# A recurrent state accumulated in PSUM instead of on VectorE, and output transposes placed at the end of their group

## The diff under test

The sum of the old state and the new product is formed in PSUM: a second product of the identity with the old state follows the first into the same bank, and ScalarE copies the sum back to S. Before, VectorE added the product to S. In the same edit the transposes of ofin and the copies to ofm, which were put off to the middle of the next group, are issued at the end of their own group.

```diff
-            pend_ofin = []
...
-                    for fn in pend_ofin:
-                        fn()
-                    pend_ofin.clear()
...
                         B.op("tensor", lambda e, pk=pk, pp=pp: e.matmul(
                             pp[:, :], sl["ktm"][pk["i"]][:, :],
-                            ubd[pk["i"]][:, :], start=True, stop=True),
+                            ubd[pk["i"]][:, :], start=True, stop=False),
                             reads=(f"ktm{i_}", f"ubd{i_}"), banks=(bknP,))
-                        B.op("vector", lambda e, pk=pk, pp=pp: e.tensor_add(
-                            pk["Sq"][:, :], pp[:, :], pk["Sq"][:, :]),
-                            reads=(pk["Sqn"],), banks=(bknP,),
-                            writes=(pk["Sqn"],))
+                        B.op("tensor", lambda e, pk=pk, pp=pp: e.matmul(
+                            pp[:, :], ident[:, :], pk["Sq"][:, :],
+                            start=False, stop=True),
+                            reads=(pk["Sqn"], "ident"), banks=(bknP,))
+                        B.op("scalar", lambda e, pk=pk, pp=pp: e.copy(
+                            pk["Sq"][:, :], pp[:, :]),
+                            banks=(bknP,), writes=(pk["Sqn"],))
                     for pk in pks:
                         i_ = pk["i"]
-                        def _ofin(pk=pk, c4=c4, i_=i_):
-                            B.op("tensor", lambda e, pk=pk: e.transpose(
-                                pk["pb"][:, pk["bo"] + 128:pk["bo"] + 256],
-                                sl["ofin"][pk["i"]][:, :],
-                                ident[:, :]),
-                                reads=(f"ofin{i_}", "ident"), banks=(pk["bkB"],))
-                            B.op("scalar", lambda e, pk=pk, c4=c4: e.copy(
-                                ofm[:, pk["q"] * ST + c4 * 128:pk["q"] * ST + c4 * 128 + 128],
-                                pk["pb"][:, pk["bo"] + 128:pk["bo"] + 256]),
-                                banks=(pk["bkB"],), writes=(f"ofm{pk['q']}_{c4}",))
-                        pend_ofin.append(_ofin)
-
-            for fn in pend_ofin:
-                fn()
-            pend_ofin.clear()
+                        B.op("tensor", lambda e, pk=pk: e.transpose(
+                            pk["pb"][:, pk["bo"] + 128:pk["bo"] + 256], sl["ofin"][pk["i"]][:, :],
+                            ident[:, :]),
+                            reads=(f"ofin{i_}", "ident"), banks=(pk["bkB"],))
+                        B.op("scalar", lambda e, pk=pk, c4=c4: e.copy(
+                            ofm[:, pk["q"] * ST + c4 * 128:pk["q"] * ST + c4 * 128 + 128],
+                            pk["pb"][:, pk["bo"] + 128:pk["bo"] + 256]),
+                            banks=(pk["bkB"],), writes=(f"ofm{pk['q']}_{c4}",))
```

## The program it belongs to

```python
def step(S, inp):
    qi, ki, ui, wi = inp
    attn_i = jnp.where(tri_incl, qi @ jnp.swapaxes(ki, -1, -2), 0.0)
    ui = ui - wi @ S
    oi = qi @ S + attn_i @ ui
    S = S + jnp.swapaxes(ki, -1, -2) @ ui
    return (S, oi)
...
o = g * o + (1.0 - g) * v_token
o = o * lax.rsqrt(jnp.mean(o * o, axis=-1, keepdims=True) + EPS) * o_norm_w
o = o.reshape(b, l, H * DV) @ o_w
```

## The kernel as it stood

| | before |
|---|---|
| time, median of 2 runs | 10,839.5 us (10,777.67 to 10,901.33) |
| the profiled execution: its time | 10,859.8 us |
| its span on the slowest core | 10,858.3 us (cores: 10,763.0 to 10,858.3) |
| TensorE matmul busy | 6,229.4 us (57%) |
| VectorE busy | 4,864.5 us (45%) |
| ScalarE busy | 3,772.8 us (35%) |
| GpSimd busy | 307.6 us (3%) |
| chain that ended last, by engine | TensorE 47%, VectorE 22%, issue 12%, ScalarE 12%, DMA 5% |

### Profiler output for the unedited kernel

One profiled execution on the slowest core, in us unless ns is written; L12 is line 12 of the kernel. 1 busy time (PEld: TensorE's weight loads), 2 busy tenths in 40 slices (PEclk: granted clock), 3 DMA queues, 4 the chain that ended last, 5 costly groups with the idle time before them and its releaser, 6 DMA issues.

```text
span 10858.3 us, 157366 instructions; the slowest of 8 cores (10763.0 to 10858.3 us)
## 1 busy us (share of the span) xinstructions
PE 6229.4 (57%) x37590; PEld 2606.2 (24%) x37590; DVE 4864.5 (45%) x15599; ACT 3772.8 (35%) x13169; POOL 307.6 (3%) x1064
## 2 busy tenths in 40 slices
PE   4444444444544444454545544443388888888888
PEld 1222222222222222222222222222023322233333
DVE  4464554546555454554545555454322222222222
ACT  1433434343343433424343343433522312223232
POOL 1000000000000000000000000000000000000000
PEclk7566675756657575665656657575588987889899
DMA  3000000100001010000100000001301010010101
GB/s 46 9 20 24 5 26 3 28 24 5 24 5 28 2 28 24 5 25 5 28 20 9 24 5 24 1 24 38 114 20 39 20 34 25 21 38 20 39 20 34
DMA packets 146801, 253.68 MB, mean 23 GB/s; under 512 B 21810, under 2 KB 54772, under 8 KB 144884
## 3 DMA queue, kind: packets, MB, share of 16 engines
q1 hardware_dynamic: 65364, 134.44, 4.4%
q0 software_dynamic: 43680, 42.04, 2.9%
q10 hardware_dynamic: 36864, 67.13, 1.6%
HBM read 218.40 MB, written 67.11 MB: 26 GB/s over the span
## 4 chain that ended last, share of the span: by engine, by line
PE 47%; DVE 22%; issue 12%; ACT 12%; DMA 5%; DVEq 1%; another core or an unknown queue 1%; ACTq 1%; SPq 0%; POOL 0%; POOLq 0%
ACT ubd L744 4%; PE P_prA L1037 3%; PE P_prA L1106 2%; PE P_sB L1037 2%; PE P_sA L1037 2%; PE P_sB L1106 2%; PE P_sA L1106 2%; PE P_prB L1106 2%; DVE convb L475 2%; PE P_prB L1037 2%; ACT scr_s L797 2%; PE P_sA L453 2%; DVE sl_Abd L626 2%; PE P_prA L453 2%; PE P_sB L453 2%
## 5 line engine op out<-in xcount | busy, mean ns | idle before, releaser
L1055 ACT ACTIVATE h_sb<-ysb 128x512 bf16<-128x512 f32 x512 | 323.3, 631 | 682.8 <-DVE ysb L1052 682.6
L791 DVE SCALAR_TENSOR_TENSOR sl_oms<-P_prA,scaq,sl_ofin 128x128 bf16<-128x128 f32 x256 | 89.8, 351 | 1046.2 <-PE P_prB L762 1032.5
L657 PE MATMUL P_bA<-ident,sl_Abd 128*128 128x128 bf16 x256 | 67.8, 265 | 820.8 <-DVE sl_ktm L584 808.5
L818 PE MATMUL P_prA<-ubd,sl_ktm 128*128 128x512 bf16 x256 | 149.7, 585 | 664.8 <-DVE sl_oms L791 479.9
L372 ACT ACTIVATE x2s_p<-attb 128x512 bf16<-128x512 bf16 x128 | 80.8, 631 | 1213.7 <-PE P_sA L367 1002.2
L1062 ACT ACTIVATE x2s_p<-h_sb 128x512 bf16<-128x512 bf16 x512 | 323.3, 631 | 77.0 <-PE P_sA L1037 1.3
L797 ACT ACTIVATE scr_s<-sl_oms 128x128 bf16<-128x128 bf16 x512 | 159.4, 311 | 522.3 <-DVE sl_oms L791 519.1
L689 DVE CAST sl_D<-P_fA 128x128 bf16<-128x128 f32 x384 | 112.1, 292 | 476.9 <-PE P_fB L677 457.0
L806 DVE RECIPROCAL scaq<-scaq 128x1 f32<-128x1 f32 x512 | 83.8, 164 | 489.3 <-ACT scaq L802 489.3
L574 ACT ACTIVATE scr_s<-P_bA 128x128 bf16<-128x128 bf16 x256 | 71.3, 278 | 608.3 <-PE P_bA L551 370.0
L1037 PE MATMUL P_prA<-attb,Wfc 128*128 128x512 bf16 x1024 | 280.4, 423 | 0.0
(11 more groups left out here) (425 smaller groups left out, 17696.3 us busy)
## 6 DMA issues: line engine op xcount, KB each, us to landing
xfc<-x SPq DMA_DIRECT2D x128, 256.0 KB, 3.6
attn_s<-attnsb ACTq DMA_DIRECT2D x128, 256.0 KB, 3.5
attf<-attn_s SPq DMA_DIRECT2D x128, 256.0 KB, 3.6
y<-ysb ACTq DMA_DIRECT2D x128, 256.0 KB, 3.5
xb<-x POOLq DMA_DIRECT2D x128, 128.0 KB, 3.0
gstage<-w_fcT SPq DMA_DIRECT2D x64, 256.0 KB, 2.8
gstage<-w_prT SPq DMA_DIRECT2D x64, 256.0 KB, 2.8
qstage<-w_fcT SPq DMA_DIRECT2D x8, 2048.0 KB, 8.4
```

Source lines behind the costliest of these rows:

```text
L657: B.op("tensor", lambda e, pk=pk: e.transpose(pk["pb"][:, pk["bo"]:pk["bo"] + 128], sl["Abd"][pk["i"]][:, :], ident[:, :]), reads=(f"Abd{i ...
L818: B.op("tensor", lambda e, pk=pk, pp=pp: e.matmul(pp[:, :], sl["ktm"][pk["i"]][:, :], ubd[pk["i"]][:, :], start=True, stop=True), reads=(f ...
L1055: B.op("scalar", lambda e, j=j: e.activation(h_sb[:, j * ST:(j + 1) * ST], ysb[:, :], AF.Gelu), reads=("ysb",), writes=(f"h_{j}",))
```

## A guess before measuring

It took the group boundaries to be bound by half-clock TensorE and hand-offs between engines, not VectorE; 112 boundaries at 0.7 us added 80 us, giving 10,920 us, a loss of 0.7%, range 10,820 to 11,010.

## Timing with the edit

Run time stayed within half a per cent, up by 0.4%.

| | before | after |
|---|---|---|
| time, median | 10,835.3 us of 42 runs | 10,882.2 us of 43 runs |
| ratio after/before | | 1.004 (95% interval 1.0023 to 1.0057) |
| the profiled execution: span of the slowest core | 10,858.3 us | 10,881.6 us |

The kernel became slower by 0.4%, about 43 us (interval 25 to 62 us).

A forecast was written before the change was run, and what follows sets the result against it.

The forecast's parts named there:

- Half-clock chain at the boundary, where VectorE's addition isn't the limit: At the end of each four-head group: TensorE at half clock, engines handing over; removing VectorE's additions frees a non-limiting engine.
- Third product earlier, two more products, TensorE done 0.3 us later: At a group's end: third product near 3287.0 instead of 3287.73, two added at 0.49 us each; TensorE about 0.3 us later.
- First output copy held up about 0.6 us behind the last state copy: At the boundary: the moved block's first copy waits about 0.6 us in ScalarE's order; next transposes wait for its third copy.
- The block costs as much at the boundary as it gives back: Four transposes and copies moved from the next group's middle to the boundary: 1.42 us given back, as much paid.
- 0.7 us for each of 112 boundaries, 80 us: Net per boundary 0.3 + 0.6 = 0.9 us at most, perhaps 0.6; over 7 boundaries in 16 stripes, 112 x 0.7 = 80 us.
- The rival, added products that lift the granted clock and shorten the next stretch: After the boundary: clock rises from 0.50, saving 32 x 5.8 us less the 80 us, giving about 10,735 us.

The follow-up runs named there:

- the sum in PSUM alone: Changed kernel with the output transposes and copies put off again to the middle of the next group: 10,864.2 us, ratio 1.0001 to the kernel before.
- the move alone: Changed kernel with VectorE adding the state again, no identity product; output transposes and copies stay at their group's end: 10,827.8 us, ratio 0.9972 to the kernel before.

## Review

### Why the prediction was right in direction and too high in size

**Main cause.** The two halves of the edit together make a queue on ScalarE at the end of each group: the first copy of a transposed output waits there behind the last state copy, and the next group's transposes wait for the output copies, because they need the same two PSUM banks. That cost 37.6 us over the 112 boundaries, more than the rest of the edit saved. (A boundary runs from the last square of a group's normalisation to the first square of the next group; a middle, from the last transpose of A to the first inversion product, is where the four output transposes and copies stood before. 64 boundaries lie within a chunk of positions and 48 between two chunks.) In the middle the block cost 1.53 us per group; at the boundary, together with ScalarE's state copies, the edit cost 1.98 us within a chunk. Over the first phase the boundaries rose by 193.9 us and the middles fell by 171.7 us, a net loss of 22 us of the 31 us by which that phase ended later. The measured loss was 43 us (25 to 62); the remainder is not attributed. What shows the queue: with the four output copies moved to VectorE and nothing else changed, the boundaries became 37.6 us shorter, boundaries and middles came to 15 us less than in the kernel before, and the time went to 0.9975 of it (0.9944 to 1.0006). What shows the banks: with each head's transpose in a bank of its own, the first copy was as late as in the changed kernel, yet the boundary fell from 6.29 to 4.80 us and the time to 0.9819 (0.9741 to 0.9897).

The steps of the prediction, in turn:

- *Half-clock chain at the boundary, where VectorE's addition isn't the limit: right, with one exception.* With the sum in PSUM alone, boundaries within a chunk stayed at 4.37 us against 4.31. But between chunks they fell from 5.23 to 4.78 us. There VectorE copies two small transposes to bgtm (the chunk's beta and gate) before the next group can use their bank; this copy started 0.81 us after them in the kernel before, behind the additions, and 0.28 us after them in the changed kernel. The prediction had no term for these 0.53 us.
- *Third product earlier, two more products, TensorE done 0.3 us later: mechanism right, size wrong.* In the changed kernel the state copy started on ScalarE 0.23 us after the last square root started and took 0.59 us. The third product started 0.96 us after that square root started, against 1.57 us before. The four products then followed at 0.38 to 0.43 us each, not 0.49 us; the 0.49 had been the mean of a stretch that held a wait (the fourth product started 0.60 us after the third). The net was 0.06 us, from the boundary with the sum in PSUM alone.
- *First output copy held up about 0.6 us behind the last state copy: right in kind, half in size.* The copy started 0.78 us after its transpose, against 0.40 us with the move alone: 0.38 us. The state copy had begun 0.11 us before the output copy could have, and ScalarE began the output copy 0.49 us after the state copy's start, without waiting out its 0.59 us (3300.05 and 3300.54 in the trace).
- *The block costs as much at the boundary as it gives back: right.* With the move alone the boundary gained 1.53 us within a chunk and the middle lost 1.53 us. The 1.42 us put in for it were 0.11 us short, on both sides alike.
- *0.7 us for each of 112 boundaries, 80 us: this is the step that failed.* Measured net, by mean boundaries after and before and by what the block took in the middle: 6.28 - 4.33 - 1.53 = 0.42 us at the 64 boundaries within a chunk, and 6.83 - 5.39 - 1.53 = -0.09 us at the 48 between chunks. The steps above give the same: 0.06 + 0.38 = 0.44 us, and 0.53 us less where the wait for bgtm had been there to lose. The two kinds were treated as one, and the two terms of the sum were put too high (0.3 and 0.6 us). So 22 us came of it and not 80. That the time lies as near the forecast as it does owes something to luck: 21 of the 43 us lie outside the boundaries and middles that the sum counts.
- *The rival, added products that lift the granted clock and shorten the next stretch: did not happen.* The granted clock was 0.63 over the first 7,500 us of either kernel, and the inversions took 2,003.2 us before and 2,005.0 us after. With the sum in PSUM alone the clock did rise, from 0.637 to 0.655 as the mean of the cores, and the inversions took 2,001.0 us: it gave back about 2 us there, not the 186 us (32 x 5.8) that the rival had put in.

**In boundaries and middles, each half helps alone and the two hurt together.** There the sum in PSUM alone saved 25 us and the move alone 24 us, yet both together lost 22 us. (The kernel times don't show the two savings: they were 1.0001 of the kernel before, 0.996 to 1.0042, and 0.9972, 0.9927 to 1.0018.) Two things explain most of the 71 us between. The queue on ScalarE costs some 38 us, and it exists only if both halves are there: with the sum alone the last state copy runs beside the next group's transposes, and with the move alone ScalarE is idle. That it is the late start and not VectorE's shorter copy (0.23 us against 0.27 us) is seen from the time between the first output copy and the next group's first transpose, 1.18 us within a chunk whichever engine copies. The rest, some 34 us, is mostly at the boundaries between chunks. There the two halves save the same wait, and it can be saved only once: the copy to bgtm started 0.81 us after its transposes in the kernel before, and 0.28 us after them with either half alone and with both. At 48 boundaries that is about 25 us, which is nearly all that either half saved. The last 8 us or so are not attributed.

The Trainium skill, page "PSUM — Partial Sum Buffer", section "Engine vs sequencer instructions", says that ScalarE's queue is strictly first in, first out. The trace of the changed kernel fits this: the copy of the first transpose started at 3300.54, behind the state copy of 3300.05, though its transpose had been issued at 3299.76. It doesn't test the rule, as the state copy was also the first to be ready; no run here does.

### What to carry to other kernels

Judge the place of a small block by what TensorE does right behind it: in the middle of this group the block cost 1.53 us, at the boundary as much when the copying engine was idle, and 1.98 us when that engine still had a 0.59 us copy ahead of it in its queue. If two engines take turns on a PSUM bank that the next stage also needs, first look for another bank: in the changed kernel that was worth 1.49 us per boundary within a chunk, nearly five times what another engine for the copies gave (0.31 us); it was not tried without the sum in PSUM. And test the halves of a joint edit apart: two savings of 24 and 25 us were the same wait, saved once, and a queue that only both halves make turned them into a loss of 22 us.

### What the runs showed of the hardware that had not been expected

- A copy of 128x512 from float32 in PSUM to bf16 took ScalarE 0.59 us, and a second one behind it started 0.48 us after the first (3297.37 and 3297.85 in the changed kernel); the prediction had put in the 0.63 us of an activation of that size from SBUF.
- The second product into the same bank, with the identity loaded as new weights, started 0.38 us after the first (3298.10 and 3298.48 in the changed kernel) at a granted clock of 0.50 in that stretch, and TensorE was not idle between the two; the next head's product followed 0.43 us later.
- Stretches bound by hand-offs repeat very well: the 112 boundaries of the changed kernel summed to 727.8 to 731.0 us on the eight cores, while the untouched second phase ranged from 3,253 to 3,341 us. A difference of 20 us is plain in the first and lost in the second.
